# Adjacency products of a graph network as two 64-row tiles with swapped PSUM halves

**Trace summary.** How to read it: one execution, slowest core, us unless ns; L and a number is a source line. 1 busy time by engine, 2 the same in 40 slices (tenths; PEclk the granted TensorE clock), 3 DMA queues, 4 the chain that set the end, 5 groups by cost and what they waited for, 6 DMA issues and landing times.

```text
span 716.0 us, 9971 instructions
## 1 busy us (share of the span) xinstructions
PE 702.6 (98%) x4230; PEld 533.6 (75%) x4230; DVE 304.9 (43%) x532; ACT 274.7 (38%) x451; POOL 115.4 (16%) x113
## 2 busy tenths in 40 slices
PE   6899999999999999999999999999999999999997
PEld 2368888887656888888665788888855588888886
DVE  4764214324657313331666622242275552134214
ACT  5554213524455412431545432253255442125212
POOL 0262001000336000200036400100023520010000
PEclk9999999999999999999999999999999999999999
DMA  9625000000704200000340700000034000000000
GB/s 342 253 71 210 1 0 1 1 1 5 260 17 183 97 1 1 1 1 0 108 158 16 279 2 1 1 0 1 1 128 141 13 1 0 1 1 1 1 0 31
DMA packets 10396, 41.70 MB, mean 58 GB/s; under 512 B 2416, under 2 KB 2928, under 8 KB 6256
## 3 DMA queue, kind: packets, MB, share of 16 engines
q1 hardware_dynamic: 10352, 41.06, 15.9%
HBM read 38.96 MB, written 2.10 MB: 57 GB/s over the span
## 4 chain that ended last, share of the span: by engine, by line
PE 95%; DMA 3%; DVE 1%; ACT 1%; SPq 0%; issue 0%; DVEq 0%
PE agg L989 69%; PE agg L948 6%; PE agg L866 4%; PE den L866 4%; PE agg L961 4%; DMA raw<-adj_t 3%; PE den L853 3%; PE den L840 2%; PE agg L1006 1%; PE den L879 1%; PE agg L891 1%; PE den L891 0%; DVE a_lo L635 0%; ACT a_hi L456 0%; SPq L300 0%; PE den L1018 0%
## 5 line engine op out<-in xcount | busy, mean ns | idle before, releaser
L989 PE MATMUL agg<-a_hi,stat 128*128 128x512 f32 x1056 | 334.8, 393 | 0.0
L989 PEld LDWEIGHTS agg<-a_hi,stat 128*128 128x128 f32 x1056 | 195.8, 188 | 47.3 <-issue 8.1
L989 PE MATMUL agg<-a_lo,stat 128*128 128x512 f32 x560 | 219.1, 391 | 0.0
L989 PEld LDWEIGHTS agg<-a_lo,stat 128*128 128x128 f32 x560 | 105.1, 188 | 25.0 <-issue 3.2
L491 ACT ACTIVATE work<-agg 128x512 f32<-128x512 f32 x70 | 41.8, 597 | 177.7 <-PE agg L989 177.7
L989 PE MATMUL agg<-a_hi,xstat 128*128 128x512 f32 x256 | 101.1, 395 | 0.0
L989 PE MATMUL agg<-a_lo,xstat 128*128 128x512 f32 x256 | 100.5, 392 | 0.0
L635 DVE TENSOR_TENSOR a_lo<-raw,a_hi 128x2048 fp32r<-128x2048 f32 x32 | 73.0, 2289 | 26.9 <-ACT a_hi L456 26.7
L658 DVE TENSOR_TENSOR work<-den,bias 128x512 f32<-128x512 f32 x32 | 22.2, 692 | 142.1 <-PE den L866 142.1
L415 POOL TENSOR_TENSOR xn<-xn,spare 128x512 f32<-128x512 f32 x16 | 36.0, 2250 | 276.4 <-DVE xstat L641 276.4
L563 ACT ACTIVATE stat<-work 128x512 fp32r<-128x512 f32 x64 | 40.5, 633 | 87.9 <-DVE work L658 87.9
(11 more groups left out here) (86 smaller groups left out, 608.4 us busy)
## 6 DMA issues: line engine op xcount, KB each, us to landing
raw<-adj_t SPq DMA_DIRECT2D x32, 1024.0 KB, 6.7
x_in<-x SPq DMA_DIRECT2D x8, 256.0 KB, 5.6
node_in<-x_feat SPq DMA_DIRECT2D x16, 128.0 KB, 6.4
out<-spare SPq DMA_DIRECT2D x7, 256.0 KB, 2.0
w_whole<-whole SPq DMA_DIRECT2D x1, 352.0 KB, 9.3
bias<-biases SPq DMA_DIRECT2D x1, 352.0 KB, 9.6
work<-weights SPq DMA_DIRECT2D x1, 320.0 KB, 11.9
mk<-mask SPq DMA_DIRECT2D x8, 4.0 KB, 7.2
```

Of the source, the lines that this page charges most:

```text
L989: ins = nc.tensor.matmul(agg[s][:, cols(h)], stationary[:, c, at], src[s][:, c, cols(h)], start=(c == 0 and i == 0), stop=(c == CH - 1 and ...
```

**Old kernel.**

- time, median of 3 runs: 718.6 us (717.17 to 718.8)
- the profiled execution: 717.75 us, span 716.0 us
- PE busy (matmuls): 702.6 us, 98% of the span
- PEld busy (weight loads, beside the matmuls): 533.6 us, 75%
- VectorE busy: 304.9 us, 43%
- ScalarE busy: 274.7 us, 38%
- GpSimd busy: 115.4 us, 16%
- chain that ended last: PE 95%, DMA 3%, DVE 1%, ACT 1%
- chain, line 989 (the split adjacency products): 69%
- chain, lines 948 and 961 (the unsplit ones): 6% and 4%
- chain, line 866 (128-wide message layers): 4% into agg, 4% into den
- granted TensorE clock: 1.0 over the span

**Reference program.**

```python
# block 0
messages = jnp.einsum('bij,bjh->bih', adjacency, h)
dh = jnp.tanh(jnp.concatenate([h, messages], -1) @ W1 + b1) @ W2 + b2
# block 1
out = jnp.einsum('bnm,bmo->bno', adj, x @ weight) + bias
# block 2: embed 64 -> 128, three rounds, project to 64
for i in range(3):
    msg = h @ Wl[i] + bl[i]
    h = relu(jnp.einsum('bnm,bmk->bnk', adjacency, msg))
out = (h @ W_proj + b_proj) * mask
# block 3: three more rounds of (h @ W + b, adj @ msg, relu), 128 wide, then Wout
x = layernorm(x + block(x))     # after each
```

**Modification.** Every matmul of a split adjacency product, of a lift layer and of a 128-wide message layer is made as two matmuls over 64 rows of the contraction, for two different PSUM banks: in phase 0 rows 0 to 63 go to half 0 and rows 64 to 127 to half 1, for all chunks and terms; in phase 1 the rows are swapped, and the sum in each bank is completed. Ahead of phase 1 TensorE waits until phase 0 of the same result has ended (`agg_halved`, `lift_halved`, `msg_halved`). A step of `DENSE_AT` is now such a pair. Both halves of a result end together, so the emptying that ScalarE did half by half is shared: ScalarE takes half 0, VectorE half 1. The phases of a lift or message layer stand one step of the running product apart; an adjacency product has nothing between its own phases. The sums of product 0 (and k = 1 of graph 1 keeps its place) go into the second bank of the other graph's `den`.

```diff
-DENSE_AT = {(k, s): (6, 22) for k in range(8) for s in range(2)}
-DENSE_AT |= {..., (1, 0): (4, 4), (1, 1): (6, 6), (4, 0): (8, 8), (4, 1): (8, 8)}
-DENSE_AT |= {(k, s): (8, 15) for k in (2, 5) for s in range(2)}
+DENSE_AT = {(k, s): (7, 24) for k in range(8) for s in range(2)}
+DENSE_AT |= {..., (1, 0): (5, 5), (1, 1): (6, 6), (4, 0): (8, 8), (4, 1): (8, 8)}
+DENSE_AT |= {(k, s): (11, 18) for k in (2, 5) for s in range(2)}
...
+            def row_tiles(phase):
+                return ((0, 0), (1, 1)) if phase == 0 else ((1, 0), (0, 1))
+
+            def lift(k, s, u, phase):
+                if phase == 0:
+                    pe.wait_ge(feat_lo_ready, n_fill(k, s, 1, u))
+                    pe.wait_ge(feat_copied, n_fill(k, s, 1, u))
+                else:
+                    pe.wait_ge(lift_halved[s], n_lift(k, 1, u))
+                for i, (wt, src) in enumerate(split_terms(LIFT_W[k])):
+                    for r, h in row_tiles(phase):
+                        ins = nc.tensor.matmul(den[s][:, cols(h)], wt[rows(r), :], src[rows(r), cols(h)],
+                                               start=(phase == 0 and i == 0), stop=(phase == 1 and i == 1))
+                        if i == 1:
+                            ins.then_inc((lift_halved if phase == 0 else lift_done)[s], 1)
+
+            def message(k, s, u, phase):
+                target = agg[s] if k in LIFT_OF else den[s]
+                at = WHOLE_COL[MSG_W[k]]
+                if phase == 0:
+                    pe.wait_ge(work_ready[s], n_work(k, 1, u))
+                else:
+                    pe.wait_ge(msg_halved[s], n_msg(k, 1, u))
+                for i in range(HC):
+                    for r, h in row_tiles(phase):
+                        nodes_at = h * HALF + i * P
+                        ins = nc.tensor.matmul(target[:, nodes_at:nodes_at + P], work[s][rows(r), nodes_at:nodes_at + P],
+                                               w_whole[rows(r), at:at + P], start=(phase == 0 and i == 0), stop=(phase == 1 and i == HC - 1))
+                        if i == HC - 1:
+                            ins.then_inc((msg_halved if phase == 0 else msg_done)[s], 1)
...
-                steps = [(c, i, h) for h in range(2) for c in range(CH) for i in range(len(terms))]
+                steps = [(c, i, phase) for phase in range(2) for c in range(CH) for i in range(len(terms))]
...
-                    ins = nc.tensor.matmul(agg[s][:, cols(h)], stationary[:, c, at], src[s][:, c, cols(h)],
-                                           start=(c == 0 and i == 0), stop=(c == CH - 1 and i == last))
+                    if phase == 1 and c == 0 and i == 0:
+                        pe.wait_ge(agg_halved[s], n_stat(k, s, 1, u))
+                    for r, h in row_tiles(phase):
+                        ins = nc.tensor.matmul(agg[s][:, cols(h)], stationary[rows(r), c, at], src[s][rows(r), c, cols(h)],
+                                               start=(phase == 0 and c == 0 and i == 0),
+                                               stop=(phase == 1 and c == CH - 1 and i == last))
...
+                if k0 in LIFT_OF:
+                    lift(k0, s0, u0, 0)
+                    aggregate(k, s, u, first, first + 1)
+                    lift(k0, s0, u0, 1)
+                    aggregate(k, s, u, first + 1, second)
+                    message(k0, s0, u0, 0)
+                    aggregate(k, s, u, second, second + 1)
+                    message(k0, s0, u0, 1)
+                    aggregate(k, s, u, second + 1, None)
+                    return
+                if k0 in MSG_OF:
+                    message(k0, s0, u0, 0)
+                    aggregate(k, s, u, first, first + 1)
+                    message(k0, s0, u0, 1)
+                    aggregate(k, s, u, first + 1, None)
+                    return
```

On VectorE (ScalarE's `fill` and `take_aggregate` lose what it takes over):

```diff
+                dve.wait_ge(agg_done[s], n_agg(k, 1, u))
+                nc.vector.tensor_copy(feat_hi[:, cols(1)], agg[s][:, cols(1)]).then_inc(feat_hi_ready, 1)
...
+            def take_half(source, s):
+                nc.vector.tensor_scalar(work[s][:, cols(1)], source[s][:, cols(1)], 0.0, None, ALU.max).then_inc(work_ready[s], 1)
```

More of the change, by code:

```diff
@@ L51 @@
 WHOLE_FIRST, BIAS_FIRST = WHOLE_COL["gcn"], BCOL["gcn"]
-DENSE_AT = {(k, s): (6, 22) for k in range(8) for s in range(2)}
-DENSE_AT |= {(0, 0): (4, 6), (0, 1): (5, 12), (7, 1): (6, 6), (1, 0): (4, 4), (1, 1): (6, 6), (4, 0): (8, 8), (4, 1): (8, 8)}
-DENSE_AT |= {(k, s): (8, 15) for k in (2, 5) for s in range(2)}
+DENSE_AT = {(k, s): (7, 24) for k in range(8) for s in range(2)}
+DENSE_AT |= {(0, 0): (4, 6), (0, 1): (5, 12), (7, 1): (6, 6), (1, 0): (5, 5), (1, 1): (6, 6), (4, 0): (8, 8), (4, 1): (8, 8)}
+DENSE_AT |= {(k, s): (11, 18) for k in (2, 5) for s in range(2)}
 DENSE_AT |= {(7, 0): (6, 6), (0, 0): (9, 18)}
@@ L66 @@
 SUMMED_K = (2, 5)
+SHARED_K = (3, 4, 6)
 ORDER = [(k, s) for k in range(8) for s in range(2)]
@@ L175, in graph_networks @@
         idle_set = sem("idle_set")
+        agg_halved = sems("agg_halved", 2)
+        lift_halved = sems("lift_halved", 2)
+        msg_halved = sems("msg_halved", 2)
         ln_rstd = sems("ln_rstd", 2)
@@ L226, in n_fill, with messages @@
             return u * (2 * len(FILLS)) + (2 * FILLS.index((k, s)) + h + 1)
+        def messages(s):
+            return den[1 - s][:, HALF:N]
         def rows(h):
@@ L452, in split_adj @@
                         if j < SLOTS - 1:
-                            act.wait_ge(a_freed[s], freed * (SLOTS - 1) + (j + 1))
+                            act.wait_ge(a_freed[s], 2 * (freed * (SLOTS - 1) + (j + 1)))
                         else:
@@ L465, in take_messages, with take_aggregate @@
                     act.wait_ge(agg_done[s], n_agg(0, h, u))
-                    nc.scalar.activation(node_in[h][rows(h), :], agg[s][rows(h), 0:HALF], ACT.Copy).then_inc(node_in_ready, 1)
+                    nc.scalar.activation(node_in[h][rows(h), :], messages(s)[rows(h), :], ACT.Copy).then_inc(node_in_ready, 1)
             def fill(k, s, u):
-                for h in range(2):
[L472 to L479, removed]
+                if s == 1:
+                    act.wait_ge(lift_done[0], n_lift(k, 1, u))
+                elif k == 5:
+                    act.wait_ge(lift_done[1], n_lift(2, 1, u))
+                act.wait_ge(agg_done[s], n_agg(k, 1, u))
+                nc.scalar.activation(feat_hi[:, cols(0)], agg[s][:, cols(0)], ACT.Copy).then_inc(feat_hi_ready, 1)
+                act.wait_ge(feat_hi_ready, n_fill(k, s, 1, u))
+                for h in range(2):
                     nc.scalar.activation(feat_mix[rows(1), cols(h)], feat_hi[rows(0), cols(h)].bitcast(F32), ACT.Copy).then_inc(feat_copied, 1)
-            def take_aggregate(k, s, u, halves=range(2)):
+            def take_aggregate(k, s, u):
                 if (k, s) in ON_RAW:
@@ L488, in take_aggregate @@
                     return
-                for h in halves:
-                    act.wait_ge(agg_done[s], n_agg(k, h, u))
+                act.wait_ge(agg_done[s], n_agg(k, 1, u))
+                for h in range(1 if k in SHARED_K else 2):
                     nc.scalar.activation(work[s][:, cols(h)], agg[s][:, cols(h)],
@@ L554, in finish @@
                     fill(k, s, u)
-                    for h in range(2):
-                        act.wait_ge(lift_done[s], n_lift(k, h, u))
-                        nc.scalar.activation(work[s][:, cols(h)], den[s][:, cols(h)], ACT.Relu).then_inc(work_ready[s], 1)
+                    act.wait_ge(lift_done[s], n_lift(k, 1, u))
+                    nc.scalar.activation(work[s][:, cols(0)], den[s][:, cols(0)], ACT.Relu).then_inc(work_ready[s], 1)
                 else:
@@ L589, in pair @@
                 if more:
-                    take_aggregate(7, 0, u, range(0, 1))
                     split_adj(0, u + 1, u, range(0, 2))
-                    take_aggregate(7, 0, u, range(1, 2))
+                    take_aggregate(7, 0, u)
                     split_adj(0, u + 1, u, range(2, 3))
@@ L601, in pair @@
                         square(0, 0, u + 1, h)
-                    take_aggregate(7, 1, u, range(0, 1))
                     for h in range(2):
@@ L605, in pair @@
                     split_adj(1, u + 1, u, range(0, 1))
-                    take_aggregate(7, 1, u, range(1, 2))
+                    take_aggregate(7, 1, u)
                     split_adj(1, u + 1, u, range(1, 2))
@@ L644, in fill @@
             def fill(k, s, u):
+                if s == 1:
+                    dve.wait_ge(lift_done[0], n_lift(k, 1, u))
+                elif k == 5:
+                    dve.wait_ge(lift_done[1], n_lift(2, 1, u))
+                dve.wait_ge(agg_done[s], n_agg(k, 1, u))
+                nc.vector.tensor_copy(feat_hi[:, cols(1)], agg[s][:, cols(1)]).then_inc(feat_hi_ready, 1)
+                dve.wait_ge(feat_hi_ready, n_fill(k, s, 1, u))
                 for h in range(2):
-                    dve.wait_ge(feat_hi_ready, n_fill(k, s, h, u))
```

(40 more changed lines are left out.)

**Estimate beforehand.** TensorE was taken to bound the kernel, through the distance between its matmuls and its stops. The sum was 718.6 - 27 (hidden gaps) + 12 (stops) + 2 (layers) + 1 (later input) = 706.6, say 706 us, range 695 to 729 us.

**Effect.** Slower: a run takes 4.4% more time than it did.

| | before | after |
|---|---|---|
| time, median | 718.7 us | 749.88 us (748.9 to 750.09, 4 runs) |
| ratio to before, 95% interval | | 1.0436 (1.0417 to 1.0454) |
| span of the profiled execution | 716.0 us | 748.3 us |
| PE busy | 702.6 us, 98% | 730.2 us, 98% |
| chain, by engine | PE 95%, DMA 3%, DVE 1%, ACT 1% | PE 89%, DMA 3%, ACT 3%, issue 3%, DVE 2% |

The change makes the kernel slower by 4.4%. TensorE still sets the time. At a stop its piece is 0.04 us.

What follows compares the result with a forecast made beforehand.

Steps and rivals of the forecast that it cites:

- Two row tiles hide what is lost at each change of weights: Split products: row tiles hide some 12 ns per weight change over 2128 matmuls, saving 26 us, plus about 1 us in lifts.
- The strongest counter-argument: The 12 ns belong to the fp32r matmul, row tiles hide nothing, only stops remain: 733 us; slower had chance 0.24.
- 51 stops at 0.18 us of flight plus 0.05 us of handoff: 51 split products wait, with nothing between, for their own first phase: 0.23 us each, adding 12 us.
- The lift and message layers cover their own swap with one step: 48 lift and message layers: one step of 0.21 us between phases covers nearly all the wait, adding 1 to 2 us.
- The later input of the layers: Lift input starts when both halves are done, 2.1 us against 2.4 us available; a miss there or at messages might add 1 us.
- Row tiles run side by side: Full-height matmuls replaced by two row tiles: each pair of half-height matmuls passes in about 214.5 ns.

**Why the prediction was wrong.**

The forecast was 706 us, faster; the kernel takes 749.9 us. The main cause is shown: each of the 51 split products now stands still once, in its middle, until TensorE's own matmuls have ended. With the swap and its wait taken out of the products the kernel took 729.6 us, 2.75% of the time before or 19.7 us less; with the wait alone added to the kernel before, it took 736.6 us, 2.63% or 18.9 us more. The account of the 31.3 us (4.36%) is the following; each of the first three terms has an interval of 1.3 to 2 us to either side, and as differences of one series of kernels they add up to the whole in any case, so the check from outside is the 18.9 us:

| part | how it was isolated | us |
|---|---|---|
| stops in 51 products | the kernel after against the same with neither swap nor wait in the products, 1.0436 - 1.0161 | 19.7 |
| row tiles and swaps in 48 lifts and messages | the latter against all at full height, 1.0161 - 1.0053 | 7.7 |
| the new places of the layers, above all one at an odd step, and the later emptying | all at full height against before, 1.0053 | 3.8 |
| row tiles in the products themselves | 48 steps take 11.11 us either way | 0 |

Of the 43 us between the forecast and the result, 27 are the gain that did not come, and 7.7 were missing at the stops, 5.7 at the layers and 2.8 at the rest. Point by point:

- *Two row tiles hide what is lost at each change of weights, 12 ns x 2128 = 26 us, and 1 us in the lifts.* This step failed, and it carried the sign. Pairs of row tiles follow each other at 227 ns, like full-height matmuls. The mistake was to compare unlike things: the 214.5 ns came from products in f32, the 226.7 from products in fp32r, and the difference was put down to the column tiles. With one product read as f32 at full height, without any tile, the pace was 858 ns a matmul, the same 214.5 ns for 512 columns. So the gap comes with fp32r and not with full height, nor with a change of weights as such. The timeline of the kernel after agrees, in its last product, where three full-height fp32r matmuls of 256 columns pass in 0.36 us, 120 ns each:

```profile
738.43 0.28 PE L1034 MATMUL agg<-a_lo,stat 128*128 128x256 f32 x1
738.54 0.40 PE L1034 MATMUL agg<-a_hi,stat 128*128 128x256 f32 x2
738.78 0.28 PE L1034 MATMUL agg<-a_lo,stat 128*128 128x256 f32 x1
```

  256 columns at 2.4 GHz are 106.7 ns and 512 are 213.3: 13 ns are left over in both, a fixed price. Whether it belongs to the fp32r matmul or to the loading of its weights stays open, as every fp32r matmul here loads its own; whether column tiles would hide it for fp32r wasn't tried either. The strongest counter-argument said that row tiles would hide nothing and only the stops be left, and in that it came out right; its 733 us still fell 17 us short, as it took the stops and the layers over at the sizes of the forecast.
- *51 stops at 0.18 us of flight plus 0.05 us of handoff, 12 us.* A stop is the wait of a split product, between its two phases, for the end of the first. The mechanism is right, the size was too small: 0.37 to 0.39 us each, 19 to 20 us. The forecast counted the time in which nothing starts, and the trace has 0.24 us for that, as the sum said. It left out what follows: behind a stop it is 0.34 us from the first matmul to the next instead of 0.23. A likely cause is that its weights can't be loaded ahead of the wait. The trace of the kernel after shows the first load behind the wait starting together with its matmul, after TensorE's weight loads had been idle for 0.53 us:

```profile
38.30 0.19 PEld L1014 LDWEIGHTS agg<-a_hi,stat 64*128 64x128 f32 x2 [0.53 <-PE agg L1014]
38.30 0.50 PE L1014 MATMUL agg<-a_hi,stat 64*128 64x512 f32 x2
38.41 0.19 PEld L1014 LDWEIGHTS agg<-a_lo,stat 64*128 64x128 f32 x2
38.64 0.40 PE L1014 MATMUL agg<-a_lo,stat 64*128 64x512 f32 x2
```

  The same 0.34 us stands behind each turn from f32 to fp32r matmuls, in both kernels, where nothing is waited for; that the missing preload is its cause at a stop is therefore argued, not shown.
- *The lift and message layers cover their own swap with one step, 1 to 2 us in all.* Wrong in size: 7.7 us. By the chains a message with its step costs 2.16 us against 1.78 + 0.23, and a lift 1.28 (0.46 + 0.23 + 0.59) against 0.93 + 0.23; that is 32 x 0.15 + 16 x 0.12 = 7 us. The forecast reckoned with the wait alone. What it left out is about 0.11 us more in each layer. In a lift the first pair behind the wait takes 0.33 us to the next (255.08 to 255.41 us in the trace), as behind a stop. In a message, which is f32, the fp32r step between its phases takes 0.34 us (268.54 to 268.88 us), a second turn from f32 to fp32r; the wait for the first phase ends at the same time, and no run parts the two.
- *The later input of the layers adds 1 us.* It is part of the 3.8 us that the change costs with every matmul at full height, but the lateness accounts for little of it. Some 3.2 us arise at one 64-wide layer, in each pair of graphs: it was moved from step 4 to step 5 of the unsplit product of graph 1, and 32 records of that product with the layer take 8.73 us instead of 7.95. The layer's input was ready in time: in the first pair of graphs of the kernel at full height, ScalarE had written it by 41.22 us, and the layer's first records start at 41.81. The likely cause is that the two column tiles of that product work in pairs of steps and one step is left alone at an odd place.
- *Row tiles run side by side.* Right: with no stop among them 96 half-height matmuls take 11.11 us, and 48 of full height take 11.11 us.

The Trainium skill, "TensorE: Matmul & The Clock Gate", section "Step-by-step: what each phase is for", says that the drain of one matmul is hidden beneath the next one, and that one standing alone pays for it. This case agrees: matmuls in flight for 0.39 us follow each other every 0.23 us, and a wait between them brings out about 0.24 us. The Trainium skill, "TensorEngine Tiling (Array Packing)", section "Gotcha 1: PSUM Pressure", has the other half: row tiles may not use one PSUM bank at the same time and the program must see to it. That is why the swap has a wait at all, and no run here swapped without one; what the wait costs was measured here at 0.37 to 0.39 us bare and nearly nothing with a message layer in front of it.

**What to carry to other kernels.**

Before a gap between matmuls is put down to their tiling, compare matmuls of one kind of number: here f32 and fp32r differed by the whole expected gain. A wait of TensorE for its own result costs its drain and its restart, 0.37 us each time here, so count such waits first, and put work for other banks ahead of each: moving 16 message layers to where the product waits took 5.2 us back. Where two column tiles take turns, look at whether a layer put between them leaves one step without its partner: one place at an odd step seems to have cost 3.2 us here. Splitting the contraction of a full-height matmul into row tiles gained nothing by itself, as the pairs went at the pace of the whole.

**What the hardware showed that was not expected.**

Going between matmuls over the whole array and row tiles seems to cost time. With full-height products around row-tiled layers the kernel took 761.4 us, with row-tiled products around full-height layers 761.3 us, against 721.1 us with all at full height and 749.9 us with all in row tiles; the second and the last of these four have the 51 stops in them, some 20 us. In the first of them a single full-height matmul between two row-tiled phases took 0.43 us of the chain instead of 0.23. A layer there costs 0.8 us more than at full height throughout ((1.061 - 1.0053) x 717 us / 48), 0.16 us of that for its own swap (7.7 us / 48) and the rest for four passages between the heights, 0.17 us each. With row-tiled products around full-height layers, 20 us are left beside the stops for two passages a layer, 0.21 us each. That the passages are the cause is read from these four times and the chains; no run changed their number alone.

It isn't the height as such that costs. The 64-wide layers are 128 rows high in column tiles, and 48 steps between two of them take 11.11 us whether the steps are full-height matmuls or pairs of row tiles. They pay already in the kernel before, where they follow the whole array (the chain over 48 matmuls between two messages at full height and between two 64-wide layers, then TensorE's timeline ahead of such a layer):

```profile
257.74 10.90 PE agg L989 x48
282.85 11.10 PE agg L989 x48
```

```profile
281.15 0.61 PE L989 MATMUL agg<-a_hi,stat 128*128 128x512 f32 x2
281.69 1.15 PE L853 MATMUL den<-w_whole,work 128*64 128x64 f32 x32
```

The first row's 48 matmuls take 0.2 us less, and the two ahead of the layer take 0.54 us to its start instead of 0.45. The layer itself takes 1.08 us there and 0.93 inside the unsplit product, which is in column tiles too. That is 0.35 us for two changes between the whole array and column tiles, 0.17 each, as for the passages above. So it may be any change of the tile's shape that costs; no run tested that.

An fp32r matmul leaves 13 ns free behind it at 256 and at 512 columns at full height, and at 512 columns in row tiles; an f32 record leaves 2.5 ns, at full height and in column tiles alike.
